# Two attention stages: a small split moved from VectorE to GpSimd, VectorE's other work cut into pieces, and one TensorE product moved inside its slot

### What is the reference?

```python
x = x + self_attn(layernorm(x))       # L1, L2: normalised q.k; G = tanh(gain * (L1 - L2))
...                                   # y = (softmax(L1 + G) - lam * softmax(L2 - G)) @ v, RMS norm, Wo, bo
x = x + cross_attn(layernorm(x), ctx, ctx)
...                                   # scores = Q K^T / 4, masked; softmax(scores) @ V, per head; w_o
x = x + ffn(layernorm(x))             # gelu(x @ W1) @ W2, W1 and W2 composed from 32 of 64 pairs
```

### What was edited?

In cross attention the split of the maxima moves from VectorE to GpSimd, and the `mxT` jobs that transpose it move from LATE to EARLY places one slot later; `o`, `group` and other jobs change slots with them. VectorE's statistics, count of masked entries and normalisation of the sequence two ahead are spread over several slots. GpSimd's order changes in step. In self attention the values of the third slot of each head (`kb == LAG`) are issued behind the slot's job and the next difference product. (`cross_statistics` and `cross_normalise` now take a list of tiles; the cut lines are that, the one-time calls ahead of the loop, and the old place of the split.)

```diff
@@ -82,11 +82,11 @@
 
 EARLY, LATE = 0, 1
 CROSS_JOBS = (
-    (0, LATE, "mxT", 0), (1, LATE, "group", 3), (2, EARLY, "yT", 0), (2, LATE, "k", 1), (3, EARLY, "yT", 1),
-    (3, LATE, "q", 1), (4, LATE, "mxT", 1), (5, EARLY, "o", 0), (5, LATE, "group", 0), (6, LATE, "v", 0),
-    (7, EARLY, "o", 1), (7, LATE, "v", 1), (8, LATE, "mxT", 2), (9, EARLY, "count", 0), (9, LATE, "group", 1),
-    (10, LATE, "xT", 0), (11, LATE, "xT", 1), (12, LATE, "mxT", 3), (13, LATE, "q", 0), (14, LATE, "k", 0),
-    (15, LATE, "group", 2))
+    (0, LATE, "group", 3), (1, EARLY, "mxT", 0), (2, EARLY, "yT", 0), (2, LATE, "k", 1), (3, EARLY, "yT", 1),
+    (3, LATE, "q", 1), (4, EARLY, "o", 0), (4, LATE, "group", 0), (5, EARLY, "mxT", 1), (5, LATE, "o", 1),
+    (6, LATE, "v", 0), (7, LATE, "v", 1), (8, LATE, "group", 1), (9, EARLY, "mxT", 2), (9, LATE, "count", 0),
+    (10, LATE, "xT", 0), (11, LATE, "xT", 1), (12, EARLY, "k", 0), (12, LATE, "group", 2), (13, EARLY, "mxT", 3),
+    (14, EARLY, "q", 0))
 CROSS_AHEAD = (
     ("k", 0, 0), ("k", 1, 0), ("v", 0, 0), ("v", 1, 0), ("xT", 0, 0), ("xT", 1, 0), ("q", 0, 0), ("q", 1, 0),
     ("k", 0, 1), ("xT", 0, 1), ("xT", 1, 1), ("q", 0, 1), ("count", 0, 0), ("mxT", -1, 0))
@@ -578,9 +578,9 @@
                         r = slice(64 * half, 64 * half + 64)
                         nc.tensor.matmul(PAIR[kb % 2][half][:], heads[r, 2 * par + 1, h, kb * P:(kb + 1) * P],
                                          heads[r, 2 * par, h, :], start=True, stop=True).then_inc(l_ps, 1)
-                    if t >= LAG:
+                    if t >= LAG and kb != LAG:
                         self_values(T, b, par, t - LAG)
-                    elif before:
+                    elif t < LAG and before:
                         self_values(T - TILES, b - 1, 1 - par, TILES + t - LAG)
                     if t in jobs.slot:
                         job = jobs.slot[t]
@@ -590,6 +590,9 @@
                     elif more:
                         pe.wait_ge(heads_ready, at(b, 128, 256))
                         difference(T + TILES, 1 - par, 0)
+
+                    if kb == LAG:
+                        self_values(T, b, par, t - LAG)
 
             for n in range(2):
                 pe.wait_ge(hot_ready, n + 1)
@@ -1171,6 +1174,17 @@
                                         zero[:].rearrange("p (a b c) -> p a b c", a=1, b=1).broadcast_to([P, NB, 4, XD]),
                                         ALU.add).then_inc(vx_ready, 1)
 
+            def split_maxima(s, g):
+
+                pool.wait_ge(m_done, at(s, 16, FREE + 16))
+                m = mx[:, :, 4 * g:4 * g + 4]
+                p3 = mxp[:, :, 0:12].rearrange("p t (j h) -> p t j h", j=3)
+                free = zero[:].rearrange("p (a b) -> p a b", a=1).broadcast_to([P, NB, 4])
+                link(nc.gpsimd.tensor_tensor(p3[:, :, 0], m, free, ALU.add))
+                link(nc.gpsimd.tensor_tensor(mxr[:], m, p3[:, :, 0], ALU.subtract))
+                link(nc.gpsimd.tensor_copy(p3[:, :, 1], mxr[:]))
+                nc.gpsimd.tensor_tensor(p3[:, :, 2], mxr[:], p3[:, :, 1], ALU.subtract).then_inc(mx_ready, 1)
+
             def mask_bias(n):
 
                 pool.wait_ge(nf_ready, n + 1)
@@ -1179,6 +1193,7 @@
 
             def cross_sequence(b, jobs, one, two):
                 new_turn()
+                split_maxima(4 * b + 1, 1)
                 pool.wait_ge(xpv_done, at(b, 16, FREE))
                 place_values(3)
                 pool.wait_ge(x_ps, at(b, 32, FREE + 2))
@@ -1190,19 +1205,25 @@
                     mask_bias(b + 1)
                     cross_parts(KC + 1, b + 1, jobs.of["k", 1])
                     cross_parts(1, b + 1, jobs.of["q", 1])
+                split_maxima(4 * b + 2, 2)
+                if two:
+                    cross_deviations(b + 2)
+                if one:
                     pool.wait_ge(xjob_read, jobs.of["v", 1] + 2)
                     pool.wait_ge(xpv_done, at(b, 16, FREE + 4))
                     place_values(0)
-                if two:
-                    cross_deviations(b + 2)
+                split_maxima(4 * b + 3, 3)
                 if one:
                     pool.wait_ge(xpv_done, at(b, 16, FREE + 8))
                     place_values(1)
+                    split_maxima(4 * b + 4, 0)
+                if two:
+                    cross_parts(KC, b + 2, jobs.of["k", 0])
+                if one:
                     pool.wait_ge(xpv_done, at(b, 16, FREE + 12))
                     place_values(2)
                 if two:
                     cross_parts(0, b + 2, jobs.of["q", 0])
-                    cross_parts(KC, b + 2, jobs.of["k", 0])
 
             new_turn()
             cross_deviations(0)
...
@@ -1390,10 +1412,14 @@
                     dve.wait_ge(mnext_ready, n)
                 vec.tensor_scalar(mf, mi, 0.0, None, ALU.is_equal).then_inc(mask_read, 1)
 
+            def sum_masked(n, half):
+
+                dve.wait_ge(mask_read, n + 1)
+                q = slice(2 * half, 2 * half + 2)
+                link(vec.tensor_reduce(msum[:, q], mf[:, q], AX.X, ALU.add))
+
             def count_masked(n):
 
-                dve.wait_ge(mask_read, n + 1)
-                link(vec.tensor_reduce(msum[:], mf, AX.X, ALU.add))
                 link(vec.tensor_scalar(notfull[:], msum[:], float(S), None, ALU.is_lt))
                 vec.tensor_scalar(nfm[:], notfull[:], MASKED, None, ALU.mult).then_inc(nf_ready, 1)
                 link(vec.tensor_reduce(newm[:], msum[:], AX.X, ALU.add))
...
@@ -1461,8 +1480,6 @@
                 for t in range(UNITS):
                     g, kb = t // NB, t % NB
                     s, maxima = 4 * b + g, one or g < 2
-                    if kb == 0 and (one or g < 3):
-                        split_maxima(s + 1, (g + 1) % 4)
                     if maxima:
                         max_tile(s + 2, (g + 2) % 4, 4 * kb)
                         max_tile(s + 2, (g + 2) % 4, 4 * kb + 1)
@@ -1475,14 +1492,16 @@
                     if (t, LATE) in jobs.slot:
                         kind, i, count_ = jobs.slot[t, LATE]
                         finish_cross(kind, i, cross_batch(kind, i, b), count_)
-                    if two and t == 4:
+                    if two and t == 3:
                         find_masked(b + 2)
+                    if two and t in (4, 5):
+                        sum_masked(b + 2, t - 4)
                     if two and t == 5:
                         count_masked(b + 2)
-                    if two and t == 6:
-                        cross_statistics(b + 2)
-                    if two and t == 8:
-                        cross_normalise(b + 2)
+                    if two and t < NB:
+                        cross_statistics(b + 2, (t,))
+                    if two and t in (7, 8):
+                        cross_normalise(b + 2, (2 * t - 14, 2 * t - 13))
                     if one and not two and t == 5:
                         vec.tensor_copy(pairm[:], lastm[:]).then_inc(pair_ready, 1)
 
...
```

More of the change, by code:

```diff
@@ L1219, in _ @@
             cross_parts(0, 1, CROSS_AHEAD.index(("q", 0, 1)))
+            split_maxima(0, 0)
             cross_sequence(0, cross_first(), True, True)
@@ L1403, in count_masked, with cross_statistics, cross_normalise @@
                 link(vec.tensor_copy(lastm[:], newm[:]))
-            def cross_statistics(n):
+            def cross_statistics(n, tiles=range(NB)):
                 xb = xs[:, bass.ds(n, 1)].rearrange("p o t d -> p (o t) d")
-                for t in range(NB):
+                for t in tiles:
                     last = vec.bn_stats(st6[:, t], xb[:, t])
                 link(last)
-                for t in range(NB):
+                for t in tiles:
                     last = vec.bn_aggr(mv[:, t], st6[:, t])
-                last.then_inc(xstats_ready, 1)
-            def cross_normalise(n):
+                if NB - 1 in tiles:
+                    last.then_inc(xstats_ready, 1)
+                else:
+                    link(last)
+            def cross_normalise(n, tiles=range(NB)):
                 dve.wait_ge(xrstd_ready, n + 1)
-                for t in range(NB):
+                for t in tiles:
                     vec.tensor_scalar(xn[:, t], xs[:, bass.ds(n, 1), t].rearrange("p o d -> p (o d)"), mv[:, t, 0:1],
@@ L1426, in max_tile @@
                                   negate=True).then_inc(m_done, 1)
[L1428 to L1436, removed]
             def finish_group(g):
@@ L1541, in _ @@
                 find_masked(n)
+                for half in range(2):
+                    sum_masked(n, half)
                 count_masked(n)
@@ L1549, in _ @@
                     max_tile(s, s, i)
-                if s == 0:
-                    split_maxima(0, 0)
             cross_sequence(0, cross_first(), True, True)
```

### Where does the old version spend its time?

One profiled execution on the slowest core, in us unless ns is written; L12 is line 12 of the kernel. 1 busy time (PEld: TensorE's weight loads), 2 busy tenths in 40 slices (PEclk: granted clock), 3 DMA queues, 4 the chain that ended last, 5 costly groups with the idle time before them and its releaser, 6 DMA issues.

```text
span 1838.7 us, 23434 instructions
## 1 busy us (share of the span) xinstructions
PE 1558.2 (85%) x6688; PEld 675.0 (37%) x6688; DVE 1069.2 (58%) x2107; ACT 882.3 (48%) x1157; POOL 463.4 (25%) x755
## 2 busy tenths in 40 slices
PE   3379898989999989558888988888899788899999
PEld 1122233233323223222333433333343355566766
DVE  3057777787777777437777777777778110112120
ACT  1157777677777877213545455554555300122221
POOL 2431606052341500173243342514411000000000
PEclk9689999999999999766989889999999989999999
DMA  3233122140303130033332323333231256400000
GB/s 144 63 66 75 53 52 77 29 99 25 77 28 75 37 66 1 34 108 108 102 97 79 90 75 96 94 98 97 52 96 30 59 130 155 115 12 23 17 17 23
DMA packets 99817, 127.51 MB, mean 69 GB/s; under 512 B 9328, under 2 KB 85808, under 8 KB 98448
## 3 DMA queue, kind: packets, MB, share of 16 engines
q1 hardware_dynamic: 95248, 117.26, 23.4%
q10 hardware_dynamic: 4480, 9.18, 2.0%
HBM read 91.41 MB, written 35.00 MB: 69 GB/s over the span
## 4 chain that ended last, share of the span: by engine, by line
PE 65%; DVE 12%; issue 7%; ACT 5%; DMA 4%; POOL 4%; SPq 2%; ACTq 0%; DVEq 0%; POOLq 0%
PE psum L566 10%; PE psum L670 6%; PE psum L837 6%; PE psum L828 6%; PE psum L696 6%; PE psum L682 5%; DVE SS L1326 4%; PE psum L660 3%; PE psum L537 3%; PE psum L549 3%; PE psum L647 2%; PE psum L556 2%; PE psum L579 2%; PE psum L778 2%; DVE mx L1425 2%
## 5 line engine op out<-in xcount | busy, mean ns | idle before, releaser
L1326 DVE SCALAR_TENSOR_TENSOR SS<-psum,cs,G 128x512 f32<-128x512 f32 x512 | 357.2, 744 | 160.6 <-ACT G L878 157.8
L1425 DVE TENSOR_REDUCE mx<-psum 128x1 f32<-128x512 f32 x512 | 334.7, 688 | 117.2 <-PE psum L670 113.2
L958 ACT ACTIVATE PP<-psum 128x1024 f32<-128x1024 f32 x256 | 259.7, 1021 | 218.2 <-PE psum L682 201.5
L566 PE MATMUL psum<-PP,v 128*64 128x512 f32 x1024 | 281.6, 629 | 46.1 <-ACT acc L908 42.4
L884 ACT ACTIVATE PP<-SS 128x1024 f32<-128x1024 f32 x256 | 269.2, 1051 | 34.5 <-DVE SS L1326 34.5
L878 ACT ACTIVATE G<-psum,cs 128x512 f32<-128x512 f32 x256 | 175.8, 687 | 144.9 <-PE psum L556 140.8
L670 PE MATMUL psum<-heads 96*128 96x512 bf16 x512 | 195.3, 415 | 56.7 <-DVE mx L1425 53.6
L682 PE MATMUL psum<-heads 99*128 99x512 bf16 x508 | 162.2, 404 | 13.2 <-issue 11.4
L696 PE MATMUL psum<-PP,vx 128*32 128x512 f32 x1024 | 143.0, 632 | 5.2 <-ACT PP L958 5.2
L670 PEld LDWEIGHTS psum<-heads 96*128 96x128 bf16 x512 | 51.4, 101 | 243.4 <-DVE mx L1425 194.4
L1384 DVE TENSOR_TENSOR xs<-psum,xs 128x512 f32 (+1 forms) x16 | 11.1, 692 | 181.0 <-PE psum L837 181.0
(11 more groups left out here) (187 smaller groups left out, 1941.7 us busy)
## 6 DMA issues: line engine op xcount, KB each, us to landing
scr_xk<-part SPq DMA_DIRECT2D x96, 128.0 KB
heads<-scr_xk SPq DMA_DIRECT2D x32, 384.0 KB, 4.1
sq<-scr_n SPq DMA_DIRECT2D x32, 256.0 KB
heads<-scr_q SPq DMA_DIRECT2D x32, 256.0 KB, 5.8
heads<-scr_k SPq DMA_DIRECT2D x32, 256.0 KB, 6.6
v<-in_mask SPq DMA_DIRECT2D x8, 1024.0 KB, 4.9
scr_k<-part SPq DMA_DIRECT2D x48, 128.0 KB
scr_xq<-part SPq DMA_DIRECT2D x48, 128.0 KB
```

The costliest lines, as they stand in the source:

```text
L566: last = nc.tensor.matmul(ACC[64 * half:64 * half + 64], v1[:, par, kb, h], PP[:, kb // 2, 2 * (kb % 2) + half], start=(kb == 0), stop=(kb ...
L958: nc.scalar.activation(PP[:, kb % 2, 2 * p:2 * p + 2], psum[:, 2 * p:2 * p + 2], ACT.Exp, scale=float(XD) ** -0.5).then_inc(xexp_done, 1)
L1326: vec.scalar_tensor_tensor(SS[:, kb % 2, half], PAIR[kb % 2][half][:], cs[:, half, h:h + 1], G[:, kb % 2], ALU.mult, (ALU.add, ALU.subtrac ...
L1425: vec.tensor_reduce(mx[:, i % NB, 4 * g + i // NB:4 * g + i // NB + 1], MAXB[i % 2], AX.X, ALU.max, negate=True).then_inc(m_done, 1)
```

### How fast was the old version?

| What | Value |
| --- | --- |
| Time, median of 3 (lowest to highest) | 1836.08 us (1834.8 to 1837.88) |
| The profiled execution: its time, its span | 1840.55 us, 1838.7 us |
| Busy share: TensorE, VectorE, ScalarE, GpSimd | 85%, 58%, 48%, 25% |
| Granted TensorE clock, mean of the span | 0.935 |
| Self attention, inside 150 to 750 us: `L566` values | 948 of them, 41.6 us idle before, 38.6 of it ended by ScalarE's `L908` copy |
| Cross attention: the `mxT` transposes of the same slot (4) in two sequences | at 1114.81 and 1193.33 us |
| Cross attention, 900 to 1450 us: GpSimd's two whole-mask operations (`L1186`, `L1177`) | 3598 and 3605 ns each |
| The same stretch: VectorE's maxima (`L1425`) | 444 of them, 688 ns each |

### What happened to the run time?

Change in run time: -1.6%.

The changed kernel takes 1805.42 us (median of 4, 1803.08 to 1807.2) against 1835.44 us for the kernel before (median of 4, 1830.32 to 1837.88): a ratio of 0.9839, with a 95% interval of 0.9815 to 0.9864. The gain of 30 us is well outside the scatter, and the time lies in the predicted range of 1770 to 1826 us, 7 us above the predicted 1798 us.

The account below looks back on a forecast made before the run. TensorE was taken to bound both stages, so only its waits could be won: 1836 us, less 45 in cross attention, plus 7 lost in self attention, gives 1798 us, with a range of 1770 to 1826 us.

Parts of the forecast that it names:

- the longest wait: Cross attention, one sequence: TensorE's 4.14 us wait for maxima, behind a 3.52 us VectorE cast while GpSimd ran its mask operation.
- the three waits: Cross attention: TensorE waits for VectorE's maxima, 3.08, 2.49 and 4.14 us a sequence; 10.5 us to be won, clock included.
- 2.4 of clock: Cross attention: after the third wait the same matmul takes 0.61 us instead of 0.39, costing about 2.4 us more.
- the wait at the sequence's start: Cross attention: the third wait, to go with the split's move, saving 4.1 us and 2.4 of clock.
- the wait for rstd: Cross attention: VectorE's 1.97 us wait for GpSimd's rstd, behind TensorE's second wait; earlier statistics save about 2 us.
- The count's wait: Cross attention: TensorE's first wait, behind the 2.28 us mask count in one piece; halving the count saves about 2 us.
- The added costs: Cross attention: about 3.5 us, from VectorE late in slots 0, 1 and 8 and the second mxT waiting for GpSimd.
- the strongest objection: Late GpSimd splits hold each mxT 2 us or more, eating the cross gain; self attention loses 13 us: 1845 us; slower 0.10.
- Seven equal sequences: Cross attention: net 7 us a sequence by 7 sequences is 49 us, of which 45 were taken.
- Self attention: Values' 42.4 us wait for ScalarE's accumulator copy moves to the job "head"; with the tanh wait, 7 us lost.
- the wait of the difference product for the tanh: Self attention: 0.69 us tanh behind ScalarE's copy, some 0.2 us in 64 slots, 13 us; an earlier tanh gives back half.

### Why was the prediction right, and where it was off?

- **The main cause.** The kernel is 30 us faster because the split of the maxima left VectorE, where its casts stood behind GpSimd's two mask operations of 3.6 us each while TensorE waited. With the split alone put back on VectorE the kernel took 1841.0 us, against 1805.4 us for the changed one and 1835.4 us for the one before. In the kernel before, one cast of 0.17 us took 3.5 us, and TensorE stood 4.1 us behind it; with the split put back two casts took 3.2 and 3.5 us, and TensorE stood 6.1 us. With the split on VectorE and those two operations cut to 0.4 us the kernel took 1807.1 us (on another chip, where the kernel before took 1840.8 us). The prediction named this cast as the reason for the longest wait, and that held. The Trainium skill, SBUF — State Buffer, section "Who interferes with whom", states that a VectorE cast can take the SBUF port pair that it shares with GpSimd, and that whichever comes second "fully blocks"; the casts that ended 0.02 to 0.03 us after GpSimd's operations agree.
- **The other parts.** VectorE's other work in pieces is worth less: 12.5 us with the split on GpSimd (1817.9 us with that work whole), 6.5 us with the split on VectorE (1847.5 against 1841.0). The new places of the jobs, with GpSimd's new order, cost some 7 us by themselves, and the self attention's order 3 us. So the kernel with only these two, 1847.5 us, lies above the one before, and split and pieces together take 42.1 us off it.
- **The sizes of the three waits.** Predicted was 10.5 us a sequence: 4.1 and 2.4 of clock for the wait at the sequence's start, 2 for the count, 2 for the wait for rstd (the reciprocal deviations that GpSimd makes for the normalisation). In a middle sequence the wait at the start went wholly. The count's wait fell only from 3.08 to 1.93 us, 1.1 and not 2: the reduce of 2.28 us became two of 1.21, the 1.93 us lie behind the second, and 0.36 us that are new lie behind the first. The wait for rstd went wholly, 2.5 us. GpSimd's order is what removed most of it, and not the pieces: with statistics and normalisation whole again 0.5 us of it came back. The clock gave back about 1.6 us in the fourth and fifth sequence and not 2.4, since it still falls behind the wait for the count: the fifth and sixth have the same waits, and they take 71.4 us at a granted clock of 0.98 and 69.8 us at 1.00 (an estimate from these two rows, taking the step from 0.96 to 0.98 to be worth the same).
- **The added costs.** Predicted was 3.5 us a sequence. In a middle sequence after the change the new wait for GpSimd's split was 0.29 us and a new one for the maxima 0.36 us. The listed waits fell by 7.1 us there (9.7 to 2.6) and the clock gave 1.6, but the sequence is only 7.1 us shorter. So about 1.6 us went into waits too short to be listed: in one slot a pair of score tiles takes 0.90 us instead of 0.60. That makes some 2.3 us of added cost, by the same estimate. That the middle sequence came out at the predicted 7 us is partly luck: some 9.4 us of gain instead of 10.5, less 2.3 instead of 3.5. In the first sequence the wait for the split was 2.26 us, as the strongest objection had it for all of them (late splits on GpSimd hold each transposed set by 2 us or more); elsewhere it was not. (The 1845 us that this objection was said to give does not add up: 1836 with no gain in cross attention and 13 us lost in self attention is 1849.)
- **Seven equal sequences: the term that was too large.** The prediction took one middle sequence for all seven. It went from 78.5 to 71.4 us, as predicted, but the seven distances between like copies of `mxT` shrank by 0.1, 5.8, 3.9, 7.1, 7.1, 8.8 and 7.9 us, 40.6 in all, not 49. In the second and third sequence TensorE did not wait for the split at all: it stood 4.1 and 3.8 us ahead of the sequence's first matmul, and the profile shows nothing that it waited for; the cast's 3.5 us passed meanwhile. After the change it stands there for 4.2 and 5.2 us, and the clock still falls. So the 4.1 us that the change was to save were not there to be saved in these two. The first distance holds 302 matmuls after the change and 289 before, so it compares unlike work. The whole was put at 45 us; the cross stage gave 38.4 in the trace and 35 us by time.
- **Self attention.** Predicted was that the wait for the copied accumulator would move to the head's transposes and that 7 us would be lost. The wait moved: 46.1 us of idle time at the values became 4.4, and the transposes, which had 0.7, got 43.0. The loss was 3 us (1805.4 us with the new order, 1802.3 with the old). The term that was too large is the wait of the difference product for the tanh, 0.2 us in 64 slots: over 59 heads the median distance from the first transpose to the difference product grew from 0.49 to 0.58 us, 0.09 us and not 0.2. This miss of 4 us and that of cross attention, 10 us by time, have opposite signs, which is why the forecast ended 7 us off.

The windows view, one row per sequence from the first on (us, busy time of each engine with the number of instructions, granted clock, DMA share, GB/s), of the kernel before and of the changed one:

```profile
839.50:911.90 72.40, 64.48 (x289) 22.52 (x287) 56.15 (x108) 34.61 (x41) 20.72 (x28) 0.83 0.35 100
911.90:994.00 82.10, 71.99 (x355) 29.77 (x355) 60.87 (x110) 41.49 (x52) 29.17 (x37) 0.90 0.30 89
994.00:1075.90 81.90, 72.09 (x356) 29.82 (x355) 60.58 (x110) 41.44 (x52) 29.17 (x37) 0.90 0.31 88
1075.90:1154.40 78.50, 67.80 (x355) 27.73 (x354) 60.05 (x110) 41.45 (x52) 29.18 (x37) 0.96 0.33 91
```

```profile
843.00:915.20 72.20, 65.96 (x302) 22.45 (x304) 54.01 (x97) 36.39 (x43) 26.89 (x48) 0.86 0.36 100
915.20:991.50 76.30, 68.79 (x359) 27.79 (x362) 53.71 (x97) 41.86 (x52) 31.72 (x53) 0.96 0.33 96
991.50:1069.50 78.00, 69.41 (x358) 28.27 (x354) 53.55 (x97) 41.94 (x52) 31.83 (x54) 0.93 0.33 93
1069.50:1141.00 71.50, 67.63 (x358) 28.00 (x354) 53.56 (x97) 42.06 (x51) 31.85 (x54) 0.98 0.35 100
1141.00:1212.40 71.40, 67.55 (x358) 27.89 (x354) 53.48 (x96) 41.99 (x51) 31.78 (x53) 0.98 0.35 101
1212.40:1282.20 69.80, 65.94 (x358) 27.07 (x354) 53.55 (x97) 41.95 (x52) 31.84 (x54) 1.00 0.36 103
```

VectorE's busy time falls from 60 to 53.6 us a sequence and GpSimd's rises from 29.2 to 31.8: the split's 3.4 us on GpSimd (four times 0.86) take the place of 7.6 us on VectorE, of which 2.8 us (16 operations of 0.17) were work and the rest was standing. In the second and third sequence the clock falls, before and after, at the standstill of 3.8 to 5.2 us at their first matmul (the pair of score matmuls behind it takes 1.03 us, not 0.60). What TensorE stands for there is open.

### What carries over to other kernels?

Here short VectorE instructions whose longest time was far above their usual one (3.5 us against 0.17) were held up by GpSimd, and were not work: look at what GpSimd runs at that time, and see whether the long instruction ends when GpSimd's does. Moving such work to GpSimd itself, where it stands in line only behind GpSimd's own operations, paid here. Before a wait is hidden by moving the instruction that waits, check whether what is put in its place waits for the same count; here both did. And read a wait in every sequence, not in one, before its gain is multiplied: in two of the seven another standstill covered it.

### What was not expected?

- The places of the jobs, which look neutral, cost, with GpSimd's new order, some 7 us as long as the split was on VectorE (1847.5 us with the split and the other work back and the new places kept, 1837.8 us before, 3 us of the difference being the self attention's order). Before, the split's first cast started 1.0 us ahead of GpSimd's first mask operation and escaped it; with the new places both casts were caught, and TensorE's wait at the start of a sequence grew from 4.14 to 6.05 us. Another wait shrank by nearly as much, so most of the loss is the clock, 0.92 over such a sequence instead of 0.96.
- VectorE's zero test of the mask (`tensor_scalar`, SBUF to SBUF) took 1.26 us in the median before and 2.1 us after; it cost TensorE no listed wait. It overlaps an operation of GpSimd's parts of 1.2 us both times: before, it started 0.26 us ahead of that operation in six of the eight sequences; after, 0.14 us behind it in five. The reduce over the same tile, whole, took 2.27 to 2.29 us in all eight sequences; GpSimd ran beside it in two of them, and there it took 2.29. The Trainium skill, SBUF — State Buffer, section "Who interferes with whom", lists `tensor_scalar` among the operations that can contend with GpSimd on trn2 and `tensor_reduce` as one that never does; these times agree.
